# Convolution preact layer on eight cores: order of the first image's variance root on ScalarE, and place of strip 7's raw loads in SyncE's queue

## The chip, the cores and the metric

The kernel runs on all eight cores of one Trainium2 chip. The batch of 16 images is split, two images to a core, and no core talks to another. The metric is the device time in microseconds of the slowest core. Times at positions in a trace are microseconds from the start of that core's span.

## What is computed

For an input of 16 x 64 x 192 x 192 (fp32) the layer is `x + conv(groupnorm(x))`:

```python
m = mean(g); s = var(g)                     # 32 groups of 2 channels
n = (x - m) / sqrt(s + 1e-5)
att, idt = n[:, :16], n[:, 16:]
k = gelu(mean(att) @ w1.T + b1) @ w2.T + b2 # a 3x3 kernel per image and channel
lk = conv13x13(att) + depthwise3x3(att, k)
y = concat([lk, idt]); out = einsum(y, fusion_w) + fusion_b
return x + out
```

So 16 "attention" channels go through a 13x13 convolution with a dynamic 3x3 kernel added to it, and 48 "identity" channels go straight to the 1x1 fusion. For the identity channels the kernel does not write a normalised copy: their scale is folded into the fusion's weights (`wx`), and their shift into a bias (`bias`), once per image. Both need the root of the variance over a whole image.

## The kernel before, in words

**Strips.** Each image is cut into T = 6 strips of 32 rows; S = 12 strips in all, s = 0 to 11, so strips 0 to 5 are the first image and 6 to 11 the second. "Fourth strip" is s = 3. Strips 0 and 1 are computed by a direct form; from s = 2 each strip is nine products (k = 0 to 8) of split fp16 operands (`z_hi`, `z_lo` by `w_hi`, `w_lo`), 21 or 24 matmuls each, at line 1282 of TensorE's program.

**Fusion.** A strip has 8 units of fusion, each a 128 x 384 fp32 product with `wx` (line 1364) into one of two banks of `fus`. VectorE empties a unit at line 1059 (`evacuate`), adding `bias` and the residual rows `rest`. The function `fusions(s)` writes the order out by hand: strip 2 carries the first 8 units, three behind product 6, three behind product 7 and two behind product 8; strips 3 and 4 carry 12 units each, strip 5 carries 8, strip 6 carries 8, strip 7 none. With two banks, a third unit waits until the first is emptied. Four units make a tile of 16 rows; strip 4 works on tiles 5, 6 and 7.

**First image's statistics.** During strip 2 TensorE has three small products in its queue behind products 2, 3 and 4: group mean (`x_group_of`, 1249), all moments (`x_all_of`, 1253) and the bias sum (`x_bias_of`, 1257). VectorE makes `x_var` from the second (`x_var_of`, 961). ScalarE takes the root (`x_root_of`, line 749, function Sqrt, whose table must be loaded first). VectorE then makes reciprocal, Newton step, `x_shift` (967) and `wx` (969) in `x_mix_of`, and TensorE's third small product waits for `x_shift`. Whatever is queued behind it on TensorE waits as well: products 5 and 6 of strip 2 and the first fusion.

**ScalarE's queue at strip 2.** In order: `share(2)` (719, empties product 0), `split_high(3)` (709 and 710, the high halves of strip 3, which waits for GpSimd's differences `zd`), `x_root_of(0)`, `place(1, 0)` and `place(1, 1)` (728, eight copies of finished strip 1 into the fusion's operand), the edge copies of strip 3 (571), `normalise(4)` (653), `odd_columns(4)` (675). VectorE's product 3 of strip 2 (1037, first writer of `y`) waits for `place(1, 0)`, product 4 for `place(1, 1)`. Between the two it takes the statistics of two chunks of the second image (`a_stats`, 871); behind product 5 it comes to the first `evacuate`. GpSimd's `split_low(3)` (579) waits for `split_high(3)`; strip 3's products wait for that.

**SyncE's queue.** SyncE issues nearly all DMAs, in one order written out by hand. For each strip s: the raw rows of strip s + 3 (`load_raw`, four DMAs, line 389, each strip's rows of the attention channels into `z_f`, which waits until GpSimd's differences of strip s + 1 have read that buffer), then for each tile of the strip `store(i)`: wait until the tile is emptied, load the residual rows of tile i + 2 (`load_rest`, two DMAs, 454; two buffers), store the tile (348), and behind all of them the image rows of tiles ten loads ahead (`load_x`, two DMAs each, 445 or 447), each waiting for the store of the slot's tile. In strip 5 two early reloads stand at the strip's head. In the kernel before, strip 5 is the exception: strip 8's raw rows are issued behind its first tile's store.

Of the kernel before, what the change touches and what calls it, by code (L numbers as in the profile page):

```python
# [47 lines left out]
T = H // ROWS  # L48
S = B * T
# [82 lines left out]
def units_until(i):  # L132

    s, tile = divmod(i, TPS)
    return NQ * s + 1 + max(n for n in range(NQ) if unit_at(s, n) // TA == tile)
# [22 lines left out]
def build(nc, x, wbase, lkflat, consts, tap, out):  # L158
    with ExitStack() as ctx:
# [270 lines left out]
        @block.sync  # L430
        def _(sp):
            def load_x(n):
                image, tile, early = LOADS[n]
                if n >= R:
                    before = LOADS[n - R]
                    if before[2]:

                        sp.wait_ge(x_stat, STAT_ORDER.index(n - R) + 1)
                    else:

                        i = before[0] * TILES + before[1]
                        sp.wait_ge(x_stored[i % STORES], 64 * (i // STORES + 1))
                for part, k, ch in idt_parts:
                    if early:
                        sp.dma_start(xr[part, n % R, :], early_v[image, tile, k, ch, :]).then_inc(x_loaded[n % R], 16)
                    else:
                        sp.dma_start(xr[part, n % R, :].rearrange("c (p n) -> c p n", p=TA),
                                     x_v[image, k, ch, TA * tile:TA * tile + TA, :]).then_inc(x_loaded[n % R], 16)

            def load_rest(i):  # L450

                image, tile = divmod(i, TILES)
                for part, k, ch in att_parts:
                    sp.dma_start(rest[part, i % 2, :].rearrange("c (p n) -> c p n", p=TA),
                                 x_v[image, k, ch, TA * tile:TA * tile + TA, :]).then_inc(rest_loaded[i % 2], 16)

            def store(i):

                sp.wait_ge(out_ready, units_until(i))
                if i + 2 < B * TILES:  # L460
                    load_rest(i + 2)
                for part, k, ch in idt_parts + att_parts:
                    store_part(sp, i, part, k, ch)

            for k in range(CHUNKS):
                load_chunk(sp, 0, k)
            n_edge, n_base = 2 * 4 * 256, 2 * 2 * 256
            for e in range(2):
                sp.dma_start(wf[:, 2 * e, 0:4:3, :], wbase[:, n_edge + 512 * e:n_edge + 512 * e + 512]
                             .rearrange("p (b n) -> p b n", b=2)).then_inc(mid_loaded, 16)  # L470
            load_raw(sp, 0, (1,))
            sp.dma_start(ef[:, 0:3:2, :, :].rearrange("p e b n -> p e (b n)"),
                         wbase[:, 0:n_edge].rearrange("p (e n) -> p e n", e=2)).then_inc(edge_loaded, 16)
            sp.dma_start(taps[:, :, :], tap.rearrange("p (n t) -> p n t", t=NT)).then_inc(taps_loaded, 16)
            sp.dma_start(m_base[:, :, :, :].rearrange("p e b n -> p (e b n)"),
                         wbase[:, n_edge + n_base:n_edge + 2 * n_base]).then_inc(base_loaded, 16)
            sp.dma_start(cst[:, MIX:NCONST], consts[:, MIX:NCONST]).then_inc(mix_loaded, 16)
            sp.dma_start(wq[:, 0:2, :], wbase[:, n_edge + 2 * n_base:n_edge + 2 * n_base + 256]
                         .rearrange("p (j n) -> p j n", j=2)).then_inc(pair_loaded, 16)
            for n in range(R + len(EARLY[0])):  # L480
                if n == 1:
                    load_raw(sp, 1)
                if n == 3:
                    load_raw(sp, 2)
                if n == R - 6:

                    sp.wait_ge(att_stat, CHUNKS)
                if n == R - 3:
                    for k in range(3):
                        load_chunk(sp, 1, k)  # L490
                    load_raw(sp, 3)

                    sp.wait_ge(static_low, 5)
                load_x(n)
            load_raw(sp, 4)
            for i in range(2):
                load_rest(i)
            for s in range(S):
                if s == 2:
                    for k in range(3, CHUNKS):  # L500
                        load_chunk(sp, 1, k)
                if 1 < s < S - 3 and s != T - 1:
                    load_raw(sp, s + 3)
                if s in (T - 1, T):

                    early = LOADS.index((1, EARLY[1][2 * (s - T + 1)], True))
                    for n in range(early, early + 2):
                        load_x(n + R)
                done = [u for units in fusions(s) for u in units if u[1] % TA == TA - 1]
                tiles = [TPS * fs + u // TA for fs, u in done]  # L510
                for i in tiles:
                    store(i)
                    if s == T - 1 and i == tiles[0]:
                        load_raw(sp, s + 3)
                for i in tiles:

                    n = load_of(i) + R
                    if n < len(LOADS):
                        load_x(n)

            for odd in range(2):
                for i in range(TPS * (S - 1), TPS * S):
                    store_rows(sp, i, odd, (idt_parts[0], att_parts[0]))

            for k in range(STORES):
                sp.wait_ge(x_stored[k], 64 * (B * TILES // STORES + sum(i % STORES == k for i in range(TPS * (S - 1), TPS * S))))
# [103 lines left out]
        def _(act):  # L630
# [73 lines left out]
            def split_high(s):  # L704

                act.wait_ge(z_diff, s - 1)
                if s >= 2:
                    act.wait_ge(conv_done, NK * (s - 1))
                nc.scalar.activation(z_hi[:, s % 2, JAB, :, :, :], zx[:, :, 1:ZI:2, :], ACT.Copy)
                nc.scalar.activation(z_hi[:, s % 2, 0:2, :, :, :].rearrange("p j e r n -> p (j e r n)"),  # L710
                                     zd[:, :, :, :, :].rearrange("p j e r n -> p (j e r n)"), ACT.Copy).then_inc(z_high, 1)
# [35 lines left out]
            def x_root_of(b):  # L747
                act.wait_ge(x_var_ready, b + 1)
                nc.scalar.activation(x_root[0:XIDT, :], x_var[0:XIDT, :], ACT.Sqrt).then_inc(x_root_ready, 1)
# [58 lines left out]
            for s in range(2, S):  # L808
                image, t = divmod(s, T)
                after = fusions(s)  # L810
                for k in range(NK):
                    if k == 0:
                        late = s in (3, T + 2, T + 3)
                        if 2 < s < S - 1 and not late:
                            split_high(s + 1)
                        if s != 2:
                            place(s - 1, 1)
                        if t == 0 and image:
                            mids_high_of(image, JB)
                        share(s)  # L820
                        if late:
                            split_high(s + 1)
                        if s == 2:
                            split_high(3)
                            x_root_of(0)
                            place(1, 0)
                            place(1, 1)
                    if s == T + 2 and k == 1:
                        x_root_of(1)
                    if k == 2 and s < S - 1:  # L830
                        pair_top(s + 1)
                    if k == 3 and s == T - 3:
                        att_root_of(1)
                    if k == 3 and s < S - 1:
                        pair_low(s + 1)
                    if k in (3, 4) and 0 < s < S - 2:
                        normalise(s + 2, 4 - k)
                    if k == 5 and 0 < s < S - 2:
                        odd_columns(s + 2)
                    if k == 4:  # L840
                        if s == T - 1:
                            mids_high_of(1, JAB)
                    if k == 5 and s == T - 3:
                        hidden_of(1)
                    if k == 8:
                        place(s, 0)
                        if s == T - 1:
                            mids_high_of(1, JA)
# [645 lines left out]
```

## Time and profile before

| | us |
|---|---|
| median of 3 runs (lowest, highest) | 330.09 (329.59, 331.01) |
| the profiled execution | 330.41 |
| span of its slowest core (core 6) | 328.6 |
| spans of its eight cores | 324.3 to 328.6 |
| granted TensorE clock, mean of each core | 0.989 to 0.997 |
| core 6: TensorE / VectorE / ScalarE / GpSimd busy | 294.2 / 206.5 / 193.8 / 136.9 |

The profiled execution's time is 1.8 us more than the span of its slowest core, since the span runs only from the first instruction to the last. The page shows core 6; the other cores' traces can be read in the same way. A wait is given in a bracket behind the instruction that ended it: idle time of its engine and who released it. A line such as "x8" stands for eight instructions merged, its duration for all of them.

### The profile page before, as it was taken

What the parts mean: (1) busy time and instruction counts of PE and PEld (TensorE: products, weight loads), DVE (VectorE), ACT (ScalarE), POOL (GpSimd) and SP (SyncE); (2) the same over time, 40 slices, a digit from 0 to 9 for tenths busy, and PEclk for the clock granted to TensorE, in tenths of its full rate; (3) what the DMA queues carried; (4) which work ended last, traced back from release to release, by engine and by line L of the source; (5) the groups of instructions that cost most, each with busy time, mean ns of one, the idle gap of its engine ahead of it and who ended that gap; (6) DMA issues with size and microseconds to landing.
All of it is one profiled execution on the core that took longest, in us unless ns stands there. A gap on an engine that the chain in (4) does not pass through costs nothing.

```text
span 328.6 us, 6668 instructions; the slowest of 8 cores (324.3 to 328.6 us)
## 1 busy us (share of the span) xinstructions
PE 294.2 (90%) x2578; PEld 240.1 (73%) x2578; DVE 206.5 (63%) x410; ACT 193.8 (59%) x239; POOL 136.9 (42%) x87
## 2 busy tenths in 40 slices
PE   0136999999699999998999999999999999999992
PEld 0033555559687888986888988999888888888870
DVE  2889989999377376384388698332544543452472
ACT  1066857994797485952893885878854865050020
POOL 4031009855707417895509715555175174000000
PEclk9999999999899999999999999999999999999999
DMA  7999996795165894699599999793068553444456
GB/s 173 295 304 199 209 262 130 167 216 95 48 154 135 197 230 125 145 224 268 142 208 257 229 187 225 194 175 50 2 158 207 141 138 106 120 125 119 120 132 181
DMA packets 40816, 55.78 MB, mean 170 GB/s; under 512 B 4496, under 2 KB 38160, under 8 KB 40784
## 3 DMA queue, kind: packets, MB, share of 16 engines
q1 hardware_dynamic: 39536, 53.78, 70.6%
q10 hardware_dynamic: 1248, 1.57, 1.7%
q8 instruction: 21, 0.34, 0.5%
q14 instruction: 11, 0.09, 0.2%
HBM read 36.46 MB, written 18.87 MB: 168 GB/s over the span
## 4 chain that ended last, share of the span: by engine, by line
PE 62%; DVE 9%; ACT 7%; DMA 4%; issue 4%; POOL 3%; SPq 2%; ACTq 0%; DVEq 0%; POOLq 0%
PE conv L1282 44%; PE fus L1364 16%; DMA rest<-in_x 3%; DVE z_lo L1003 1%; ACT z_f L653 1%; DVE xr L1059 1%; DVE zx L998 1%; DMA out<-xr 1%; ACT xr L728 1%; DVE w_lo L937 1%; POOL wab L620 1%; POOL zd L545 1%; ACT z_hi L710 1%; SPq L348 1%; SPq L389 1%
## 5 line engine op out<-in xcount | busy, mean ns | idle before, releaser
L1282 PE MATMUL conv<-z_lo,w_hi 128*128 128x192 f16 (+1 forms) x660 | 163.7, 248 | 0.0
L1282 PE MATMUL conv<-z_hi,w_hi 128*128 128x192 f16 (+1 forms) x660 | 163.7, 248 | 0.0
L1282 PE MATMUL conv<-z_hi,w_lo 128*128 128x192 f16 (+1 forms) x660 | 163.7, 248 | 0.0
L728 ACT ACTIVATE xr<-y 32x384 f32<-32x384 f32 x92 | 50.7, 551 | 66.8 <-DVE y L1037 65.7
L1059 DVE SCALAR_TENSOR_TENSOR xr<-fus,bias,rest 128x384 f32<-128x384 f32 x94 | 56.9, 614 | 30.7 <-PE fus L1364 26.8
L1364 PE MATMUL fus<-xr,wx 128*128 128x384 f32 x188 | 72.4, 496 | 1.8 <-DVE xr L1059 1.6
L1282 PEld LDWEIGHTS conv<-z_lo,w_hi 128*128 128x128 f16 x660 | 64.7, 98 | 12.3 <-issue 12.1
L1282 PEld LDWEIGHTS conv<-z_hi,w_hi 128*128 128x128 f16 x660 | 65.2, 99 | 7.3
L1282 PEld LDWEIGHTS conv<-z_hi,w_lo 128*128 128x128 f16 x660 | 64.7, 98 | 0.1
L653 ACT ACTIVATE z_f<-z_f,shf,scl 64x2112 f32<-64x2112 f32 (+2 forms) x28 | 46.3, 1668 | 0.4
L878 DVE BATCH_NORM_STATS2 x_stats<-xr 96x6 f32<-96x512 f32 x72 | 44.1, 674 | 1.0 <-DMA xr<-in_x 0.8
L1364 PEld LDWEIGHTS fus<-xr,wx 128*128 128x128 f32 x188 | 31.2, 190 | 13.3 <-issue 3.7
L540 POOL TENSOR_TENSOR zx<-z_f,zx 128x539 f32<-128x539 f32 x10 | 16.0, 1602 | 58.1 <-ACT zx L675 58.0
L545 POOL TENSOR_TENSOR zd<-zx 128x735 f32<-128x735 f32 x20 | 31.9, 1616 | 0.8
L579 POOL TENSOR_TENSOR z_lo<-zx,z_hi 128x735 f16<-128x735 f32 x10 | 16.0, 1603 | 36.1 <-ACT z_hi L710 36.1
L579 POOL TENSOR_TENSOR z_lo<-zd,z_hi 128x735 f16<-128x735 f32 x20 | 31.0, 1573 | 0.0
L1037 DVE SCALAR_TENSOR_TENSOR ab<-conv,cscale,s 128x192 f32<-128x192 f32 x20 | 8.2, 417 | 34.3 <-ACT s L719 21.1
L1311 PE MATMUL conv<-z_hi,w_hi 128*128 128x384 f16 (+1 forms) x80 | 27.0, 337 | 2.8 <-DVE z_lo L1003 2.8
L1311 PE MATMUL conv<-z_lo,w_hi 128*128 128x384 f16 (+1 forms) x80 | 27.0, 337 | 0.0
L1311 PE MATMUL conv<-z_hi,w_lo 128*128 128x384 f16 (+1 forms) x80 | 26.9, 337 | 0.0
L1037 DVE SCALAR_TENSOR_TENSOR y<-conv,cscale,y 128x192 f32<-128x192 f32 x40 | 15.8, 412 | 16.2 <-PE conv L1282 16.0
L571 ACT ACTIVATE zq_lo<-z_lo 64x564 f16<-64x564 f16 x20 | 13.5, 673 | 10.0 <-POOL z_lo L579 9.8
(150 smaller groups left out, 308.2 us busy)
## 6 DMA issues: line engine op xcount, KB each, us to landing
xr<-in_x SPq DMA_DIRECT2D x60, 288.0 KB, 7.8
out<-xr SPq DMA_DIRECT2D x44, 288.0 KB, 3.6
rest<-in_x SPq DMA_DIRECT2D x48, 96.0 KB, 2.8
out<-xr SPq DMA_DIRECT2D x44, 96.0 KB, 3.7
z_f<-in_x SPq DMA_DIRECT2D x28, 132.0 KB, 8.7
xr<-in_x SPq DMA_DIRECT2D x6, 384.0 KB, 10.4
att_in<-in_x SPq DMA_DIRECT2D x6, 384.0 KB, 9.2
xr<-in_wbase SPq DMA_DIRECT2D x1, 1024.0 KB, 15.1
```

What stands on the lines that cost most here:

```text
L540: engine.tensor_tensor(zx[:, XE, :, :], z_f[:, s % 2, :, 0:ZC:4], odd, ALU.subtract)
L545: last = engine.tensor_tensor(zd[:, j, :, :, :], zx[:, :, 2 * j:2 * j + 2 * ZR - 1:2, :], zx[:, :, 1:ZI:2, :], ALU.subtract)
L571: last = nc.scalar.activation(zq[64 * b:64 * b + 64, s % 2, :, :, :], z[0:64, s % 2, :, XO, b:b + NR, 2:1 + NW], ACT.Copy)
L579: last = engine.tensor_tensor(z_lo[:, s % 2, j, :, :, :], at, z_hi[:, s % 2, j, :, :, :], ALU.subtract)
L653: last = nc.scalar.activation(dst, src, ACT.Identity, bias=shift, scale=scale)
L728: last = nc.scalar.activation(dst, src, ACT.Copy)
L878: last = nc.vector.bn_stats(x_stats[0:XIDT, 3 * (index % TILES) + h, :], xr[0:XIDT, n % R, 512 * h:512 * h + 512])
L1037: nc.vector.scalar_tensor_tensor(out=dst, in0=in0, scalar=cscale[:, 0:1], in1=src, op0=ALU.mult, op1=ALU.add).then_inc(post, 1)
L1059: nc.vector.scalar_tensor_tensor(out=xr[:, load_of(i) % R, cols], in0=fused(g), scalar=bias[:, image:image + 1], in1=rest[:, i % 2, cols], ...
L1282: ins = nc.tensor.matmul(dst[:, :, n0:n1], w, z, start=(first and i == 0 and n == 0), stop=(last and i == len(some) - 1 and n == 2))
L1311: ins = nc.tensor.matmul(dst[:, :, n0:n1], w, z[:, e, by:by + NQ, n0 + m:n1 + m], start=(first and i == 0 and n == 0), stop=(last and not ...
L1364: nc.tensor.matmul(fused(g), wx[:, image, :], xr[:, n % R, HALF * (u % TA):HALF * (u % TA) + HALF], start=True, stop=True).then_inc(fuse_d ...
```

## The change

Two edits, in the programs of two engines; no instruction is added or taken away.

```diff
@@ SyncE @@
-                if 1 < s < S - 3 and s != T - 1:
+                if 1 < s < S - 3 and s != T - 2:
                     load_raw(sp, s + 3)
...
                 for i in tiles:
                     store(i)
-                    if s == T - 1 and i == tiles[0]:
+                    if s == T - 2 and i == tiles[0]:
                         load_raw(sp, s + 3)
@@ ScalarE, at product 0 of strip 2 @@
                         if s == 2:
+                            x_root_of(0)
                             split_high(3)
-                            x_root_of(0)
                             place(1, 0)
                             place(1, 1)
```

The first edit makes strip 4 (T - 2) the exception in place of strip 5 (T - 1). In strip 4 the four raw DMAs of strip 7 go from ahead of `store(5)`, with its residual rows of tile 7, to behind it. In strip 5 the four raw DMAs of strip 8 go from behind `store(8)` to the strip's head, ahead of the two early reloads and of `store(8)` with the residual rows of tile 10. The second edit puts the root ahead of the high halves of strip 3.

## Rows read from the trace of the kernel before

**Rows 1.** Spans of cores: us from first to last instruction, mean granted clock.

```profile
core 1: 326.5 us, clock 0.995
...
core 6: 328.6 us, clock 0.993
```

**Rows 2.** Waits of TensorE, core 6, 80 to 160 us: total us, times, longest.

```profile
PE small L1257 <- DVE x_shift L967: 2.8, 1, 2.8
PE fus L1364 <- DVE xr L1059: 1.6, 3, 1.3
```

**Rows 3.** Waits of TensorE, core 1, 70 to 320 us.

```profile
PE fus L1364 <- DVE xr L1059: 1.3, 3, 1.0
```

**Rows 4.** Timeline of ScalarE, core 6: start, duration, engine, line, what [idle before].

```profile
80.02 0.42 ACT L719 ACTIVATE s<-conv,cscale 128x192 f32<-128x192 f32 x1 [2.64 <-PE conv L1282]
83.92 0.83 ACT L709 ACTIVATE z_hi<-zx 128x735 f16<-128x735 f32 x1 [3.48 <-POOL zd L545]
...
86.09 1.28 ACT L749 ACT_TABLE_LOAD   x1
...
87.61 4.46 ACT L728 ACTIVATE xr<-y 32x384 f32<-32x384 f32 x8
```

**Rows 5.** Timeline of VectorE, core 6.

```profile
84.08 0.15 DVE L961 TENSOR_SCALAR x_var<-small 96x1 f32<-96x1 f32 x1 [1.75 <-PE small L1253]
84.27 0.74 DVE L1037 SCALAR_TENSOR_TENSOR ab<-conv,cscale,s 128x192 f32<-128x192 f32 x2
...
88.54 0.15 DVE L967 SCALAR_TENSOR_TENSOR x_shift<-small,x_rstd 96x1 f32<-96x1 f32 x1
...
89.95 0.62 DVE L1037 SCALAR_TENSOR_TENSOR y<-conv,cscale,ab 128x384 f32<-128x384 f32 x1 [0.70 <-ACT xr L728]
...
95.07 1.26 DVE L1059 SCALAR_TENSOR_TENSOR xr<-fus,bias,rest 128x384 f32<-128x384 f32 x2 [1.48 <-PE fus L1364]
```

**Rows 6.** Stretches of core 6: busy of PE, PEld, DVE, ACT, POOL, granted clock, DMA, GB/s.

```profile
88.00:92.00 4.00, 3.25 (x21) 3.07 (x22) 3.16 (x10) 3.90 (x8) 2.60 (x2) 0.57 0.00 0
152.00:156.00 4.00, 2.74 (x21) 1.79 (x19) 2.60 (x6) 1.60 (x3) 0.66 (x1) 1.00 1.02 356
```

**Rows 7.** Timeline of ScalarE, core 1.

```profile
84.18 0.83 ACT L709 ACTIVATE z_hi<-zx 128x735 f16<-128x735 f32 x1 [1.25 <-POOL zd L545]
...
86.35 1.28 ACT L749 ACT_TABLE_LOAD   x1
```

**Rows 8.** Timeline of VectorE, core 1.

```profile
86.57 0.15 DVE L961 TENSOR_SCALAR x_var<-small 96x1 f32<-96x1 f32 x1 [1.75 <-PE small L1253]
...
90.23 0.62 DVE L1037 SCALAR_TENSOR_TENSOR y<-conv,cscale,ab 128x384 f32<-128x384 f32 x1 [0.70 <-ACT xr L728]
...
93.89 1.26 DVE L1059 SCALAR_TENSOR_TENSOR xr<-fus,bias,rest 128x384 f32<-128x384 f32 x2 [0.29 <-PE fus L1364]
```

**Rows 9.** Timeline of SyncE's DMA queue, core 6.

```profile
140.54 2.15 SPq L389 DMA_DIRECT2D z_f<-in_x  x4
142.73 0.91 SPq L454 DMA_DIRECT2D rest<-in_x  x2
...
170.62 0.85 SPq L454 DMA_DIRECT2D rest<-in_x  x2
```

**Rows 10.** Tile rest on the same queue, core 6, 142.5 to 143.5 us.

```profile
DMA to landing us min/median/max: 9.0/9.4/9.7
```

**Rows 11.** Page of core 6, DMA issues: count, KB each, median us to landing.

```profile
rest<-in_x SPq DMA_DIRECT2D x48, 96.0 KB, 2.8
```

**Rows 12.** DMA view, core 6, 136 to 160 us.

```profile
DMA packets 3099, 4.94 MB, mean 206 GB/s; under 512 B 425, under 2 KB 2807, under 8 KB 3095
```

**Rows 13.** Timeline of VectorE, core 6, 136 to 165 us.

```profile
140.90 1.13 DVE L1059 SCALAR_TENSOR_TENSOR xr<-fus,bias,rest 128x384 f32<-128x384 f32 x2
...
153.40 0.62 DVE L1059 SCALAR_TENSOR_TENSOR xr<-fus,bias,rest 128x384 f32<-128x384 f32 x1 [3.17 <-DMA rest<-in_x]
```

**Rows 14.** Chain that ended last, core 6, in order of time: start, us, what.

```profile
157.48 5.79 PE conv L1282 x69
```

## The prediction

> **What bounds the kernel.** I first read the spans. One core of eight sets the time, and the cores are of two kinds that core 6 (328.6, the slowest) and core 1 (326.5, the slowest of its kind) stand for [rows 1]. The profiled execution took 330.41, so 1.8 us lie outside the span; its time is 0.3 over the median of 330.09. Second, the page's busy shares: TensorE is busy in 294 of the 328.6 us, so a moved instruction of another engine helps only where TensorE idles. Third, therefore, TensorE's waits. On core 6 it waits 2.8 us once for `x_shift`, and 1.6 us for emptied fusion banks, 1.3 of it at one place [rows 2]. On core 1, over 70 to 320 us, the longest wait for a bank is 1.0 of 1.3 [rows 3]. The two edits aim at just these. From strip 5 to the end of the last products no other wait of TensorE stands in these views, so what is gained or lost here arrives at the end whole.
>
> **Edit 1, the root first: core 6.** Before, ScalarE starts the high halves at 83.92, is through with them at 86.09, loads the Sqrt table for 1.28 us, takes the root in 0.2 us and starts placing at 87.61 [rows 4]. `x_var` was ready at 84.08 + 0.15 = 84.23 [rows 5]. So the root comes 3.1 us later than its input allows.
>
> What the change makes of this depends on where the table load stands: ahead of the wait for `x_var`, or behind it. Core 1 answers. There the load starts at 86.35 [rows 7], while `x_var` is written from 86.57 to 86.72 [rows 8]. The load does not wait. Now it will start right behind `share(2)`, at 80.02 + 0.42 = 80.44 [rows 4], and be over at 81.7, in a gap of 3.48 us in which ScalarE sat idle anyway.
>
> New times on core 6: root 84.26 to 84.46; high halves from 84.49, which is 0.57 later than before; placing from 84.49 + 2.17 + 0.03 = 86.69, 0.92 earlier than 87.61. On VectorE the two `ab` instructions end at 85.01; the chain from the root's end (86.09 + 1.28 + 0.2) to the end of `x_shift` took 88.69 - 87.57 = 1.1 us [rows 4, 5], so `x_shift` is ready at 86.1. TensorE had run dry at 88.75 - 2.8 = 86.0, its small product following `x_shift` by 0.06. Its stall of 2.8 goes down to 0.2: the third small product comes 2.6 earlier.
>
> The stall had a second price. After it the granted clock of core 6 is 0.57 in the mean over 88 to 92 us, so for part of it the clock is at the lower of its two levels (1.2 against 2.4 GHz) [rows 6]: 3.25 busy us times 0.43 is 1.4 us of work lost. That should go too.
>
> But not all of 2.6 + 1.4 arrives. The first `evacuate` was at 95.07, released by the fusion product [rows 5]. VectorE must now reach it. Its `y` instruction at 89.95 was released by the first four placings, so it moves with the placing, 0.92 earlier, to 89.03. From `y` to the point where VectorE is free for the first `evacuate`, core 1 takes 93.89 - 0.29 - 90.23 = 3.37 us without a wait (product 3, four chunk halves, bias, products 4 and 5) [rows 8]. So 92.40. The fusion product is there by 95.07 - 2.6 = 92.4 even at the low clock, and earlier at the full one. **The first emptying moves from 95.07 to 92.4: 2.7 us gained on core 6.** It is VectorE, behind ScalarE's placings, that is late next; TensorE will stand some 1.5 us in front of its third fusion unit, the two banks being full.
>
> What of edit 1 lies under cover: the high halves of strip 3 end 0.57 later, and GpSimd's `split_low` with them. Strip 3's products, which want both, stand on TensorE behind products 7 and 8 and eight fusion units, the first of which is emptied at 92.4; at 84 ns a matmul (69 in 5.79 us [rows 14]) a product of 24 is 2.0 us, so there are over 4 us from the first emptying alone and the half microsecond is hidden. If it were not, it would cost its 0.57.
>
> **Edit 1: core 1.** This core is about 2 us late on TensorE and so late with `x_var`: ready at 86.72, where its high halves had started at 84.18 [rows 7, 8]. Now ScalarE stands still for `x_var` with the high halves queued behind it: root 86.75 to 86.95, high halves at 86.98, 2.80 later. The table load and root (1.28 + 0.2 + 0.03 us) no longer stand between them and the placing, so the placing moves by 2.80 - 1.51 = 1.29 later. `y` goes from 90.23 to 91.52, VectorE is free for the first `evacuate` at 94.89, which began at 93.89 before [rows 8]. **Core 1 loses 1.0 us.** Everybody behind the root on ScalarE waits along: the high halves, GpSimd's low halves, both placings.
>
> **Edit 2, strip 7's raw rows behind `store(5)`.** In strip 4 SyncE issues the four raw DMAs from 140.54, right behind six image loads, and reaches the residual rows of tile 7 at 142.73 [rows 9]. These land 9.0 to 9.7 us after issue [rows 10], the last near 152.9, and VectorE, idle for 3.17 us, empties tile 7's first unit at 153.40 [rows 13]; TensorE loses 1.3 by it on core 6 and 1.0 on core 1 [rows 2, 3]. The tile in whose buffer they land is emptied at 140.90 + 1.13 = 142.03 [rows 13], so the issue can come forward only by 0.7 us. The larger part is the queue: four raw DMAs of 16 channels by 11 rows by 192 fp32 pixels, 0.135 MB each and 0.54 MB together, no longer stand ahead of them. Between 136 and 160 us the core moves 206 GB/s [rows 12], so 0.54 MB is 2.6 us. Bounds: 0.7 if the bytes ahead made no difference, 3.3 if both count. I take 3.3, since such rows took 9 us here against 2.8 in the median of all 48 [rows 11]; what TensorE needs is 1.3. So the wait goes whole: **1.3 us on core 6, 1.0 on core 1.** Its clock did not fall over the 1.3 us stall (1.00 from 152 to 156 [rows 6]), so nothing is to be had there.
>
> What is moved elsewhere by edit 2: strip 7's raw rows are issued some 3 us later and are wanted only at product 3 of strip 5, when tile 7's remaining units of strip 4 and three products have gone by; by the 9 us that loads take at this place they land at about 153 to 155, with 5 us or more to spare. In strip 5 the raw rows of strip 8 go ahead of the early reloads. `store(8)` with tile 10's residual rows began at 170.62 [rows 9], behind product 4 of strip 5, and moves by four more issues ahead of it, 2.15 us at most. Landing 9.7 us later and 2.6 more for the raw bytes ahead gives 185.1. They are wanted behind product 2 of strip 6: seven products of 2.0 us and four fusion units later, after 186. The cost is nothing, 1 us at worst.
>
> **The sum.** Core 6: 328.6 - 2.7 - 1.3 = 324.6. Core 1: 326.5 + 1.0 - 1.0 = 326.5. The other cores of core 6's kind have the same long stall for `x_shift` and shorter spans; the others of core 1's kind have shorter spans too. Core 1 is now the slowest: 2.1 us less than 328.6. With 1.8 outside the span that is 328.3 for an execution like the profiled one, and 328.0 taken from the median. The gain of most cores is twice that of the metric. Which core is late with TensorE's start differs by execution, but one at least will be.
>
> **A page's rule on the table load.** The Trainium skill (ScalarE: Activation LUTs, "What ACT_TABLE_LOAD costs") puts a switch at about 1283 ns for the load and 1380 ns for a drain, 2.66 us together. The trace agrees on the load, 1.28 us; between its end (87.37) and the placing (87.61) only the root fits, and I see no drain there [rows 4]. By the page's sum, started at 80.44, the switch is over at 83.1 on core 6, still ahead of `x_var`; if it stood behind the wait (second rival) it would add an estimated 1.4 us more to that rival's time, 331.0.
>
> **Rivals.**
> *The residual rows are no earlier* (14%). The issue gains only 0.7 us, and if the transfer is slow because all cores draw on memory there and not because of what is queued ahead, the wait stays. For it: the same queue moves 356 GB/s from 152 to 156 [rows 6] but much less before. Against it: the median of 2.8 us [rows 11]. Core 1 then stands at 327.5: 329.0 from the median.
> *The table load waits with the root* (4%): core 1's high halves, placings and first emptying are 1.3 us later still, 327.8, so 329.3. Core 1's load, begun before `x_var` was there, speaks against it [rows 7, 8].
> *The clock falls in the new gap* (11%): TensorE stands 1.5 us before the third fusion unit. After 2.8 us it fell, after 1.3 it did not [rows 2, 6]. Price 1.4 on core 1: 327.9, so 329.4.
> *Slower: a later core* (6%). ScalarE now waits for `x_var` in front of everything else. The loss grows with the lateness of `x_var` until that is ready where the table load used to end (84.18 + 2.17 + 1.28 = 87.6 on core 1); from there on it is 2.2 us whole. A core 1 us later than core 1, of a kind that the profile did not draw, with the residual rows no earlier, ends at 326.5 + 1.0 + 2.2 = 329.7, so 331.2. It decides from 1 us of further lateness.
> *More* (5%): no core starts late; then core 6's kind sets the end, 324.6 to 325.2, so 326.3.
>
> **Numbers.** Forecast 60%, 328.0, own range 327.0 to 329.0 (0.5 for how the late core happens to start, 0.5 for the one term or the other). The range over the cases is 326.6 to 329.8. What a measurement can tell from no change is 0.5%, 1.65 us, so faster means below 328.4. Four fifths of the forecast's 60%, the "more" case and a little of the rivals give 0.56; slower 0.06; the rest 0.38.
>
> **What would show it.** In the changed trace: the table load right behind `share(2)` and over before `x_var`; the wait of line 1257 for `x_shift` near 0.2 on core 6's kind, with the clock at 1.00 through 88 to 92; the first `evacuate` near 92.4 with VectorE not idle before it, and near 94.9 on a late core; no wait of VectorE for `rest` near 150. The forecast is wrong if the residual rows still take 9 us, if a late core loses more than 1.5, or if a wait for `z_f` or `rest` shows up after 160.

## The result, and the profile after

| | before | changed |
|---|---|---|
| median us | 330.98 (13 runs) | 327.95 (13 runs) |
| lowest, highest | 329.59, 332.80 | 326.82, 330.89 |
| the profiled execution | 330.41 | 327.33 |
| span of its slowest core | 328.6 (core 6) | 325.4 (core 1) |
| spans of all its cores | 324.3 to 328.6 | 322.7 to 325.4 |

The ratio of the changed kernel to the one before is 0.9922, with a 95% interval of 0.9893 to 0.9950: 0.8% faster, 2.6 us of 331 (the two medians are 3.0 apart). A few executions run in a second, slower state (370 to 377 us), and ratios and medians are taken over the others. The forecast was 328.0, against a median of 330.09 from three runs; ten more runs have moved that median to 330.98.

Spans and clocks of the changed kernel, in the order of [rows 1]:

```profile
core 1: 325.4 us, clock 0.996
...
core 6: 322.7 us, clock 0.995
```

Core 6 has gained 5.9 us and core 1 1.1 us, but not all of it is the change. Core 6 starts strip 2 0.4 us earlier, strip 2 is 2.9 shorter (28.75 to 25.87 us from one `share` to the next) and strip 4 is 1.5 shorter (26.77 to 25.27). Its last fusion products start 4.8 us earlier (315.96 against 320.73), and the other 1.1 us lie in the last stores behind them. On core 1 the last products start only 0.4 us earlier, and 0.7 of its 1.1 us are the last stores. From the `share` of strip 5 to the end of the span the cores of the kernel before take 165.8 to 167.1 us and those of the changed one 165.7 to 166.7, so this part differs from core to core in both. The metric is the slowest core's, and the slowest is now core 1, as the sum had it; but no core has to keep its kind from one execution to the next, so cores are compared below by what they do and not by their number.

ScalarE and then VectorE of core 6 in the changed kernel (start, duration, engine, line, what, idle before), to lay beside [rows 4] and [rows 5]:

```profile
79.60 0.42 ACT L719 ACTIVATE s<-conv,cscale 128x192 f32<-128x192 f32 x1 [2.66 <-PE conv L1282]
80.04 1.28 ACT L749 ACT_TABLE_LOAD   x1
83.84 0.20 ACT L749 ACTIVATE x_root<-x_var 96x1 f32<-96x1 f32 x1 [2.52 <-DVE x_var L961]
83.95 0.82 ACT L709 ACTIVATE z_hi<-zx 128x735 f16<-128x735 f32 x1
...
86.12 4.53 ACT L728 ACTIVATE xr<-y 32x384 f32<-32x384 f32 x8
```

```profile
83.66 0.15 DVE L961 TENSOR_SCALAR x_var<-small 96x1 f32<-96x1 f32 x1 [1.75 <-PE small L1253]
...
88.50 0.62 DVE L1037 SCALAR_TENSOR_TENSOR y<-conv,cscale,ab 128x384 f32<-128x384 f32 x1 [2.54 <-ACT xr L728]
...
91.79 1.13 DVE L1059 SCALAR_TENSOR_TENSOR xr<-fus,bias,rest 128x384 f32<-128x384 f32 x2
```

The table load begins 0.02 us behind `share(2)` and is over at 81.32, in what was idle time. The root starts 0.03 us behind the end of `x_var`, and the high halves start 0.11 us behind the start of the root. The first emptying has no bracket: VectorE goes straight into it, so it is no longer the fusion product that releases it. It comes at 91.79, 7.98 us behind `x_var` (83.66 + 0.15); before it came 10.84 behind (95.07 - 84.23).

The same on core 1, beside [rows 7] and [rows 8]:

```profile
82.57 0.42 ACT L719 ACTIVATE s<-conv,cscale 128x192 f32<-128x192 f32 x1 [4.72 <-PE conv L1282]
83.02 1.28 ACT L749 ACT_TABLE_LOAD   x1
86.82 0.20 ACT L749 ACTIVATE x_root<-x_var 96x1 f32<-96x1 f32 x1 [2.52 <-DVE x_var L961]
86.93 0.82 ACT L709 ACTIVATE z_hi<-zx 128x735 f16<-128x735 f32 x1
...
89.09 3.39 ACT L728 ACTIVATE xr<-y 32x384 f32<-32x384 f32 x6
```

```profile
86.63 0.15 DVE L961 TENSOR_SCALAR x_var<-small 96x1 f32<-96x1 f32 x1 [1.75 <-PE small L1253]
...
91.46 0.62 DVE L1037 SCALAR_TENSOR_TENSOR y<-conv,cscale,ab 128x384 f32<-128x384 f32 x1 [2.52 <-ACT xr L728]
...
94.75 1.13 DVE L1059 SCALAR_TENSOR_TENSOR xr<-fus,bias,rest 128x384 f32<-128x384 f32 x2
```

Here ScalarE has the table at 84.30 and stands for 2.52 us before the root, with the high halves behind it, which in the trace before started at 84.18. The first emptying is 7.97 us behind `x_var` (86.78); before it was 7.17 (93.89 - 86.72). That is the loss of this late core, 0.8 us; against cores 2 and 3 of the trace before, late as well and at 7.5, it is 0.5.

TensorE's waits on core 6, 70 to 320 us (total, times, longest), beside [rows 2], and the stretch that answers to [rows 6]:

```profile
PE fus L1364 <- DVE xr L1059: 1.6, 2, 1.4
```

```profile
88.00:92.00 4.00, 3.12 (x26) 2.23 (x23) 3.50 (x9) 3.90 (x7) 2.58 (x2) 1.00 0.21 44
```

The wait of line 1257 for `x_shift` is no longer among them. The new 1.4 us wait is the one before the third fusion unit. The clock is 1.00 in 88 to 92, where it was 0.57.

SyncE's queue on core 6 beside [rows 9], and the landing of tile 7's residual rows beside [rows 10]:

```profile
133.12 4.41 SPq L445 DMA_DIRECT2D xr<-in_x  x6
138.77 0.80 SPq L454 DMA_DIRECT2D rest<-in_x  x2
139.60 2.92 SPq L348 DMA_DIRECT2D out<-xr  x4
142.57 2.07 SPq L389 DMA_DIRECT2D z_f<-in_x  x4
```

```profile
DMA to landing us min/median/max: 5.3/5.6/5.9
```

The residual rows land 5.3 to 5.9 us after issue where it was 9.0 to 9.7, at about 145 at the latest. VectorE's emptying of tile 7's first unit, which had waited 3.17 us for them [rows 13], shows no wait for a DMA; it is the second of the pair merged at 146.32:

```profile
146.32 1.26 DVE L1059 SCALAR_TENSOR_TENSOR xr<-fus,bias,rest 128x384 f32<-128x384 f32 x2 [1.63 <-PE fus L1364]
...
149.65 1.26 DVE L1059 SCALAR_TENSOR_TENSOR xr<-fus,bias,rest 128x384 f32<-128x384 f32 x2
```

In strip 5 the other half of the edit shows in the queue of core 6:

```profile
161.29 2.86 SPq L389 DMA_DIRECT2D z_f<-in_x  x4
164.19 1.89 SPq L447 DMA_DIRECT2D xr<-in_x  x4
166.13 1.35 SPq L454 DMA_DIRECT2D rest<-in_x  x2
```

Tile 10's residual rows are issued behind four raw DMAs and four image loads. They take 11.6 to 11.7 us to land and are there at about 178.7.

### The profile page after: what moved, and what is told of

It reads as the page before. It is cut to its first block, busy times and chain, and to the rows that moved or that the text cites. A ratio compares the mean times of both kernels' runs of the same rounds, so it can differ in the third digit from the quotient of the medians.

```text
span 325.4 us, 6668 instructions; the slowest of 8 cores (322.7 to 325.4 us)
## 1 busy us (share of the span) xinstructions
PE 294.7 (91%) x2578; PEld 239.6 (74%) x2578; DVE 206.1 (63%) x410; ACT 194.1 (60%) x239; POOL 137.1 (42%) x87
## 4 chain that ended last, share of the span: by engine, by line
PE 85%; DVE 4%; ACT 1%; issue 1%; DVEq 0%; ACTq 0%
PE conv L1282 51%; PE fus L1364 19%; PE conv L1311 12%; PE fus L1311 2%; DVE a_stats L871 1%; DVE xr L1059 1%; ACT xr L728 1%; DVE zx L998 1%; DVE z_f L982 1%; ACT z_hi L710 0%; DVE y L1037 0%; PE conv L1364 0%; DVE z_lo L1003 0%; PE fus L1320 0%; DVE a_st L895 0%
## 5 line engine op out<-in xcount | busy, mean ns | idle before, releaser
L1311 PE MATMUL conv<-z_hi,w_hi 128*128 128x384 f16 (+1 forms) x80 | 27.9, 349 | 2.7 <-DVE z_lo L1003 2.7
L1311 PE MATMUL conv<-z_lo,w_hi 128*128 128x384 f16 (+1 forms) x80 | 27.9, 349 | 0.0
L1311 PE MATMUL conv<-z_hi,w_lo 128*128 128x384 f16 (+1 forms) x80 | 27.8, 347 | 0.0
L1037 DVE SCALAR_TENSOR_TENSOR y<-conv,cscale,ab 128x384 f32<-128x384 f32 x20 | 12.3, 616 | 12.8 <-PE conv L1282 9.5
## 6 DMA issues: line engine op xcount, KB each, us to landing
xr<-in_x SPq DMA_DIRECT2D x6, 384.0 KB, 10.8
```

What stands on the lines that cost most here:

```text
L1037: nc.vector.scalar_tensor_tensor(out=dst, in0=in0, scalar=cscale[:, 0:1], in1=src, op0=ALU.mult, op1=ALU.add).then_inc(post, 1)
L1311: ins = nc.tensor.matmul(dst[:, :, n0:n1], w, z[:, e, by:by + NQ, n0 + m:n1 + m], start=(first and i == 0 and n == 0), stop=(last and not ...
```

## Experiments

One figure runs through them: the time from the end of `x_var` (line 961) to the first emptying (line 1059). It strips off how late a core happens to be. Three kinds of cores are told apart. On an early core TensorE gets to the third small product (line 1257) in time and, in the order before, waits 2.3 to 2.8 us there. On a core with TensorE late, it gets there later by itself and waits 0.5 to 0.8. On a core with the statistics late, TensorE has to wait at the first or second small product (lines 1249 and 1253) for VectorE's statistics of the image.

| kernel | early cores | cores with TensorE late | cores with the statistics late |
|---|---|---|---|
| before | 9.3, or 10.8 to 11.1 with the low clock | 7.2 to 7.5 | none drawn |
| SyncE's moves alone (root as before) | 9.3 to 9.4, or 10.6 to 12.4 with the low clock | 7.4 to 7.5 | 6.7 |
| changed, and the root's move alone | 8.0 | 8.0 | 8.0 (changed) |
| place first (two traces) | 6.7 (7.2 on one) | 6.7 | 7.6 |
| table early | 7.9 to 8.0 | none drawn | 6.7 |
| table behind | 9.5 | 9.5 | 9.5 |

**The root's move alone.**

```diff
-                if 1 < s < S - 3 and s != T - 2:
+                if 1 < s < S - 3 and s != T - 1:
...
-                    if s == T - 2 and i == tiles[0]:
+                    if s == T - 1 and i == tiles[0]:
```

> Only the root's move; SyncE's order is that of before. Theory (two separate gains, two kinds of cores): cores with an early x_var empty the first fusion unit 2.7 us earlier and lose the 2.8 us wait for x_shift, cores with a late x_var lose 1.0 us; the wait for tile 7's residual rows stays, 9 us from issue to landing, 1.0 to 1.9 us of TensorE. The slowest core is a late one at about 327.5, so the ratio to before is about 0.997. Rival (the root carries the whole gain and the residual rows were late only because of it): ratio 0.992 and no wait for the residual rows.

Measured: ratio 0.9952 (0.9923 to 0.9980), slowest core 326.8. Tile 7's residual rows need 6.8 to 9.7 us from issue to landing, and four of eight cores wait for them, 0.3 to 1.1 us of TensorE; the expectation had 1.0 to 1.9 on all. Core 2 of this kernel, its waits of TensorE and the landing:

```profile
PE fus L1364 <- DVE xr L1059: 2.5, 3, 1.4
```

```profile
DMA to landing us min/median/max: 9.6/9.7/9.7
```

The 2.5 us are the two waits of the changed kernel (1.6) and 0.9 more for the rows. On the eight cores strip 4 lasts from 25.3 us, without a wait, to 26.6, measured from one `share` to the next. So with the raw rows ahead of them the residual rows are late also where the root stands first, and the rival falls. The theory's ratio, 0.997, lies inside the interval; its slowest core, 327.5, was 0.7 too high.

**SyncE's moves alone.**

```diff
                         if s == 2:
-                            x_root_of(0)
                             split_high(3)
+                            x_root_of(0)
```

> Only SyncE's moves; the root stands behind the high halves as before. Theory: the wait for x_shift stays at 2.7 to 2.8 us on cores with an early x_var, with the lower clock behind it on most; tile 7's residual rows land 5 to 7 us after issue in place of 8 to 10 and nobody waits for them; slowest core about 327.3, ratio 0.996. Rival (the rows are slow because memory is busy there, not because of what is queued ahead): 8 us or more from issue to landing, TensorE's wait of over 1 us stays, ratio 1.00.

Measured: ratio 0.9961 (0.9930 to 0.9992), slowest core 327.7. The residual rows take 5.3 to 7.9 us on all cores, and strip 4 is 25.3 us on six of them, 25.4 and 25.8 on the others; on the core with 25.8 VectorE was held up there by image rows (a wait of 1.35 us), not by the residual rows. The wait for `x_shift` stays on the four early cores, at 2.3 to 2.8 us. Only two of the four show the lower clock behind it, where the expectation had it on most. Core 2:

```profile
PE small L1257 <- DVE x_shift L967: 2.7, 1, 2.7
PE fus L1364 <- DVE xr L1059: 0.3, 2, 0.2
```

```profile
DMA to landing us min/median/max: 5.3/5.7/6.0
```

Over all eight cores the median landing of tile 7's residual rows is 8.4 us in the mean with the root's move alone (7.0 to 9.7) and 6.2 with SyncE's moves alone (5.6 to 7.1). So the raw rows ahead in the queue were what made them late, not memory being busy in general. The two halves alone bring 0.48% and 0.39%, together 0.87%; the whole change brings 0.78%. Within their intervals, 0.3% either way, they add up, and the traces show each at a place of its own.

This run also drew a core of a third kind, which no core of the profile before had shown. On its core 3 the wait is for line 1249, the group sums, since the last tiles of the image had reached VectorE late:

```profile
PE small L1249 <- DVE x_st L951: 2.7, 1, 2.7
```

```profile
90.05 0.15 DVE L961 TENSOR_SCALAR x_var<-small 96x1 f32<-96x1 f32 x1 [1.48 <-PE small L1253]
...
96.91 1.26 DVE L1059 SCALAR_TENSOR_TENSOR xr<-fus,bias,rest 128x384 f32<-128x384 f32 x2 [0.71 <-PE fus L1364]
```

`x_var` is ready at 90.20 and the first emptying comes 6.71 us behind it, released by the fusion product.

**Place first.** The loss of a late core comes from the high halves and the first four placings being queued behind `x_var`. The placings don't need the high halves, and the gap between `share(2)` and GpSimd's differences is idle on ScalarE.

```diff
                         if s == 2:
+                            place(1, 0)
                             x_root_of(0)
                             split_high(3)
-                            place(1, 0)
                             place(1, 1)
```

> The changed kernel with place(1, 0) ahead of the root, in the gap in which ScalarE is idle. Theory (VectorE's first emptying is held by the first four placings behind the high halves): product 3's instruction on VectorE comes right behind wx, at about 86.7 on an early core; the first emptying is then released by the fusion product, 0.8 to 1.2 us earlier than in the changed kernel on both kinds of cores; slowest core about 324.3, ratio to before 0.988. Rival (VectorE or the fusion product is bound by something else, or the four placings push the table load behind x_var): first emptying not earlier, ratio 0.992.

Measured: ratio 0.9883 (0.9840 to 0.9925), slowest core 324.8. VectorE of core 0 in this kernel:

```profile
84.00 0.15 DVE L961 TENSOR_SCALAR x_var<-small 96x1 f32<-96x1 f32 x1 [1.75 <-PE small L1253]
...
90.85 1.26 DVE L1059 SCALAR_TENSOR_TENSOR xr<-fus,bias,rest 128x384 f32<-128x384 f32 x2 [1.08 <-PE fus L1364]
```

The first emptying comes 6.70 us behind `x_var` (84.15) and is released by the fusion product again. 1.27 us of the changed kernel's 7.97 were the placings. On six of the eight cores TensorE has no wait over 0.2 us left from 70 us on; the other two wait 0.5 and 0.9 for `x_shift` and are at 7.2 and 7.6. The theory stands for the six. On the other two a part of the rival came true, as the second run of this kernel shows below.

**Table early.** The other way to spare the late cores: load the table early, leave the root where it was. (`spare` is a column that nothing reads.)

```diff
                         if s == 2:
-                            x_root_of(0)
+                            nc.scalar.activation(spare[:, :], c("ones")[:, 0:1], ACT.Sqrt)
                             split_high(3)
+                            x_root_of(0)
```

> SyncE's order is the changed one; on ScalarE a square root of a constant into a spare column goes ahead of the high halves so that the Sqrt table is loaded there, and the root itself stands behind the high halves as before. Theory (the table load was the larger part of what delayed the root; a late x_var should not hold up the high halves): on an early core the first emptying comes as in the changed kernel (within 0.3), TensorE's wait for x_shift is about 1.4; on a late core it comes 1.0 to 1.3 us earlier than in the changed kernel; slowest core about 324.3, ratio 0.988. Rival (the order of root and high halves is what counts, the load nothing): early cores go back by about 2 us, ratio 0.996.

Measured: ratio 0.9885 (0.9841 to 0.9930); the profiled execution's slowest core is 328.3, a core with the statistics late by 3.7 us. On its six early cores the first emptying comes 7.9 to 8.0 us behind `x_var`, with a wait of 1.3 us for `x_shift`. Core 0:

```profile
PE small L1257 <- DVE x_shift L967: 1.3, 1, 1.3
PE fus L1364 <- DVE xr L1059: 0.3, 2, 0.2
```

On core 5, with `x_var` at 90.51, the first emptying comes 6.70 behind it, where the changed kernel has 7.97; core 7, with the statistics late as well, has 6.70 too. So for an early core the order of root and high halves brings nothing over the early load: the table load of 1.28 us, not the order, was the larger part of what the change removed. The rival falls. The kernel had no core with TensorE alone late, so that part of the expectation is read only from the cores with the statistics late. Its ratio is that of place first, 0.9883, to within 0.0002.

**Table behind the wait.** What if the load had not been free?

```diff
                         if s == 2:
+                            act.wait_ge(x_var_ready, 1)
+                            nc.scalar.activation(spare[0:XIDT, :], x_var[0:XIDT, :], ACT.Gelu)
                             x_root_of(0)
```

> The changed kernel with a Gelu of x_var into a spare column ahead of the root, which forces the Sqrt table to be loaded behind x_var. Theory (the load is free only because it begins ahead of the wait): from the end of x_var to the first emptying 7.97 us in the changed kernel on every core; here 1.28 for the load and about 0.2 for the extra instruction more, 9.4 to 9.5, on every core; TensorE waits about 1.5 for x_shift on early cores. Slowest core 1.5 later than the changed kernel's, ratio to before about 0.996. Rival by the Trainium skill's sum for a switch (ScalarE: Activation LUTs, What ACT_TABLE_LOAD costs; an estimate of 2.66 us with a drain): 10.8 from x_var to the first emptying, ratio about 1.000.

Measured: ratio 0.9969 (0.9941 to 0.9997). ScalarE of core 0:

```profile
83.76 0.20 ACT L824 ACTIVATE spare<-x_var 96x1 f32<-96x1 f32 x1 [3.82 <-DVE x_var L961]
83.97 1.28 ACT L749 ACT_TABLE_LOAD   x1
85.26 0.20 ACT L749 ACTIVATE x_root<-x_var 96x1 f32<-96x1 f32 x1
```

The first emptying comes 9.46 us behind `x_var` on this core and 9.44 to 9.47 on all eight, 1.49 more than in the changed kernel: 1.28 for the load and 0.2 for the extra instruction. TensorE waits 1.1 us for `x_shift` (0.9 on one core), less than the 1.5 expected, and 1.8 in place of 1.4 before the third unit. The Trainium skill (ScalarE: Activation LUTs, "What ACT_TABLE_LOAD costs") puts a switch at 2.66 us with a drain, and by that sum the first emptying would come an estimated 10.8 us behind `x_var`. No drain shows here, neither ahead of the load (0.01 us behind the Gelu) nor behind it (0.01 us to the root). The measurement decides: a switch on this path costs 1.28 us.

**Strip 8's raw rows behind their store too.**

```diff
-                if 1 < s < S - 3 and s != T - 2:
+                if 1 < s < S - 3 and s not in (T - 2, T - 1):
...
-                    if s == T - 2 and i == tiles[0]:
+                    if s in (T - 2, T - 1) and i == tiles[0]:
```

> The changed kernel, but strip 8's raw rows stay behind store(8) as before, so that only strip 7's are moved. Theory (the half of the edit in strip 5 costs and brings nothing): tile 10's residual rows land some 2 us sooner after issue than the 11.7 of the changed kernel, no wait of TensorE appears or goes, ratio 0.992 as the changed kernel. Rival (strip 8's raw rows were wanted early, or their bytes ahead of the image loads cost something): 0.5% away from that, either side, with a wait of TensorE or of normalise(8) to show for it.

Measured: ratio 0.9901 (0.9866 to 0.9935), slowest core 325.9. Tile 10's residual rows on core 6:

```profile
DMA to landing us min/median/max: 7.4/7.9/8.3
```

They land 3.8 us sooner after issue than on core 6 of the changed kernel, not the 2 expected, and no core has a wait of TensorE over 0.2 us behind strip 5 in either. The ratio is 0.2% below the changed kernel's, inside both intervals, so whether the half in strip 5 costs a little is not decided.

**The changed kernel and place first again, side by side.**

> The changed kernel itself, on the chip and beside the kernel before that the others of this call share. Expected ratio 0.992, 7.97 us from x_var to the first emptying on every core. If cores are drawn with the group sums late (line 1249 waits for the statistics), their x_var comes 3 to 6 us later and they set the slowest span at 328 to 330, with this order as with the one before.

> The changed kernel with place(1, 0) ahead of the root, again, beside the changed kernel on one chip. Theory: 6.70 us from x_var to the first emptying on every core against 7.97, so the metric is 1.2 to 1.3 us (0.4%) below the changed kernel's, ratio to before about 0.988. Rival (the difference seen was chance in which cores start late): ratio equal to the changed kernel's.

Measured: the changed kernel 0.9924 (0.9895 to 0.9953), place first 0.9893 (0.9860 to 0.9927); medians 327.79 and 327.01. All eight cores of the changed kernel have 7.96 to 7.98 us from `x_var` to the first emptying. Its slowest, core 3 with 327.2 (328 to 330 expected), was again one with the statistics late:

```profile
PE small L1249 <- DVE x_st L951: 2.7, 1, 2.7
PE fus L1364 <- DVE xr L1059: 1.6, 2, 1.4
```

In place first five cores have 6.7 and three 7.55 to 7.56, where the expectation had 6.70 on all. These three show a wait of 0.9 us for `x_shift` and one of 0.4 for line 1253. ScalarE of one of them, core 1:

```profile
80.09 0.42 ACT L719 ACTIVATE s<-conv,cscale 128x192 f32<-128x192 f32 x1 [2.57 <-PE conv L1282]
84.42 2.21 ACT L728 ACTIVATE xr<-y 32x384 f32<-32x384 f32 x4 [3.91 <-DVE y L1016]
86.65 1.28 ACT L749 ACT_TABLE_LOAD   x1
87.95 0.20 ACT L749 ACTIVATE x_root<-x_var 96x1 f32<-96x1 f32 x1
```

The four placings wait for VectorE's last products of strip 1 (line 1016), here until 84.42. The table load stands behind them and begins at 86.65, when `x_var` is already there (86.64), so that the load is no longer free. The same happens on cores 5 and 7 and on core 7 of the first trace, which had 7.6; on its core 3, with 7.2, the load begins ahead of `x_var` but ends 0.9 us behind it. That is the second half of the rival written down for place first: the placings push the table load behind `x_var`.

Side by side, place first stands at 0.9893 against 0.9924 for the changed kernel; the first runs of the two gave 0.9883 and 0.9922. That is some 0.3 to 0.4% each time, in line with 1.27 us on most cores, though the intervals overlap. Table early, at 0.9885, can't be told from it. Its first emptying comes 1.27 us later on early cores (7.97 against 6.70) and 0.85 us earlier on those with the statistics late (6.70 against 7.55), and it is often such a core that sets the metric. The two together, the early load and the placings behind it but ahead of the root, were not run.

## Why the prediction was right, and where it missed

*The table load does not wait.* Shown: it begins 0.02 to 0.03 us behind `share(2)` on every core, and forcing it behind the wait costs 1.49 us, 1.28 of it the load.

*Core 6's kind, the first emptying 2.7 us earlier, at 92.4.* That is 8.17 us behind `x_var`; measured 7.97 on all cores. The gap from the start of the root to that of the high halves is 0.11 us and not 0.23: I had put the instructions end to end. Compared with the 10.84 before, 2.87 us were gained and not 2.7. Half of that is the clock: core 5 of the trace before, with the same stall at the full clock, was at 9.34, and for such a core the gain is 1.4. VectorE behind the placings is late next, as forecast, and place first shows what that is worth, 1.27 us.

*The stall of 2.8 us down to 0.2, the clock back at 1.00, 1.5 us before the third unit.* Measured: no wait for `x_shift`, 1.00, 1.4 us. The clock did not fall in the new gap on any of the eight cores. In the changed order it is below 1.00 between 86 and 94 us on one core only of the two profiled executions, the one that had waited 2.7 us for line 1249.

*Core 1's kind loses 1.0 us.* Mechanism right, size 0.8 against core 1, by the same 0.2.

*Tile 7's residual rows 3.3 us earlier, 0.7 by the issue and 2.6 by the bytes.* On core 6 the issue went from 142.73 to 138.77, 3.96 earlier, of which 3.3 are the whole strip's being earlier, so 0.7; issue to landing went from 9.4 to 5.6 in the middle, 3.8. The second term was too small by 1.2 on this core; on core 1 it is 2.5 (8.7 to 6.2), and in the mean of the eight cores 2.4 (8.6 to 6.2), near the 2.6 of the sum. The wait that it had to cover went whole.

*Nothing lost in strips 5 and 6.* No wait of TensorE, as forecast, and tile 10's residual rows were there at 178.7, not 185.1; 4.8 of these 6.4 us are only that strip 5 begins earlier (156.74 against 161.53). But the list of covers had missed one transfer: the image loads behind strip 8's raw rows feed VectorE's statistics of the second image, and on core 1 these now wait 2.93 us and on core 7 3.2, where the longest such wait behind 160 us was 1.5 on any core before:

```profile
203.13 1.88 DVE L878 BATCH_NORM_STATS2 x_stats<-xr 96x6 f32<-96x512 f32 x3 [2.93 <-DMA xr<-in_x]
```

It cost nothing in time: TensorE has no wait there. With strip 8's raw rows back behind their store the longest such wait is 1.1 us.

*The slower rival was mispriced.* It charged a late core 2.2 us. The cores with the statistics late show it: 7.96 in the changed order against 6.71 in the order before, 1.25 us. The step that failed looked only at the placings; in the old order such a core is held by the fusion product (6.7 us behind `x_var`), not by ScalarE. It also took lateness to come from TensorE alone. The kind of core that the profile did not draw exists, by another cause, and is the slowest core in six of the ten executions profiled here (327.2 in the changed kernel's second, 327.7 with SyncE's moves alone, 328.3 in table early, 330.0 in table behind, and, less late, 324.8 and 325.6 in place first).

*The sum.* On core 6 the two terms, forecast at 2.7 and 1.3 us, came to 2.9 and 1.5. 326.5 for the slowest core by the forecast, 325.4 in the profiled execution. Of the 1.1 us between them 0.2 is the loss (0.8, not 1.0) and 0.2 strip 4 (26.51 to 25.27 from one `share` to the next on core 1, 1.2 and not 1.0). The other 0.7 is no term: it lies in the last stores, which differ from core to core in both kernels. That the median came to 327.95, within 0.1 of the forecast, is in part luck. The kernel before turned out 0.9 us slower than its first three runs, and the gain is 2.6 to 3.0 us where 2.1 were forecast. The 331.0 given for the second rival with a drain mixes two bases: 1.4 us on top of that rival's 329.3 is 330.7.

## What to carry to other kernels

In this kernel the function table is loaded where the engine reaches its instruction, not where the input is ready. Putting an instruction of the new function into an idle gap ahead of the wait made the switch free, and a square root of a constant does for that as well as the real one. Moving an instruction with a wait to the front of an in-order queue helps the cores on which its input is early and charges the others with everything queued behind it. Check all kinds of cores, and ask which of the work behind it could go in front; what goes in front can be late itself, as the placings were. Issue a transfer that somebody waits for ahead of bulk loads that nobody wants for a strip: here 0.54 MB ahead of the residual rows cost them 2.4 us of landing in the mean, and TensorE up to 1.9 us in strip 4 (27.18 us on core 4 of the kernel before, 25.27 on the same core of the changed one).

## What the runs showed of the hardware

The same stall of TensorE for `x_shift`, 2.7 to 2.8 us, left the granted clock at full on core 5 of the trace before and on cores 0 and 7 with SyncE's moves alone. It took the clock down on cores 0, 4, 6 and 7 of the trace before, at a price of 1.5 to 1.7 us (9.3 against 10.8 to 11.1 us from `x_var` to the first emptying). On core 2 with SyncE's moves alone the price was 3.0 (12.4 against 9.4), and on core 1 of the same trace the clock fell (0.50 from 90 to 92 us) behind a stall of 2.3 us. The waits of 2.7 to 4.2 us for the statistics were followed by the lower clock on all five cores that had them. Where the longest wait in strip 2 was 1.8 us or less, the clock stayed at 1.00 on every core profiled. On ScalarE a following instruction starts 0.11 us behind the start of a root over one column that is shown as 0.20 us long.
